# More identity products at the start, a smaller set in the first attention steps, and a later order of transfers

**Profiler page.** How to read it: one execution, slowest core, us unless ns; L and a number is a source line. 1 busy time by engine, 2 the same in 40 slices (tenths; PEclk the granted TensorE clock), 3 DMA queues, 4 the chain that set the end, 5 groups by cost and what they waited for, 6 DMA issues and landing times.

```text
span 843.1 us, 26514 instructions
## 1 busy us (share of the span) xinstructions
PE 787.1 (93%) x9599; PEld 706.6 (84%) x9600; DVE 410.7 (49%) x1396; ACT 502.3 (60%) x1302; POOL 461.9 (55%) x567
## 2 busy tenths in 40 slices
PE   7999889989899889969899999999999999999994
PEld 6999767777777767848899999999999999999993
DVE  3565566888888874969422222222222222222221
ACT  2565357999999974736655545555445555555550
POOL 2333445556656562510376666666666666666653
PEclk9999898999999999979999999999999999999997
DMA  9430101321100001783132333333333223333332
GB/s 309 148 113 19 51 3 60 92 66 38 41 17 12 16 3 57 244 306 157 39 46 46 52 51 51 44 46 49 50 50 47 45 47 51 50 51 44 45 45 26
DMA packets 44088, 57.51 MB, mean 68 GB/s; under 512 B 7744, under 2 KB 37056, under 8 KB 44000
## 3 DMA queue, kind: packets, MB, share of 16 engines
q0 software_dynamic: 17024, 20.25, 15.9%
q1 hardware_dynamic: 24224, 33.70, 12.4%
q10 hardware_dynamic: 2752, 2.37, 0.9%
HBM read 34.60 MB, written 19.41 MB: 64 GB/s over the span
## 4 chain that ended last, share of the span: by engine, by line
PE 51%; DMA 2%; DVE 2%; issue 1%; POOL 0%; DVEq 0%; POOLq 0%
PE ps_h L1399 31%; PE ps_y L1408 15%; PE ps_xt_moe L1389 2%; PE ps_h L1373 1%; DMA out<-y_sb,dest 1%; PE ps_y L173 1%; DMA x_in<-normed_rows,source_i 0%; DVE at_row L1244 0%; POOL out L1159 0%; DVE running L1211 0%; POOL prob_in L1145 0%; DVE work L1225 0%; DVE slot_f L1226 0%; DVE dense L1252 0%; DVE in_tile L1241 0%
## 5 line engine op out<-in xcount | busy, mean ns | idle before, releaser
L1399 PE MATMUL ps_h<-x_t,w_tile 128*128 128x128 f32 x2432 | 284.0, 275 | 0.0
L1399 PEld LDWEIGHTS ps_h<-x_t,w_tile 128*128 128x128 f32 x2432 | 277.6, 192 | 0.1
L1291 DVE TENSOR_TENSOR hidden_t<-gated,ps_h 128x512 f32<-128x512 f32 x76 | 52.4, 689 | 247.1 <-PE ps_h L1399 247.1
L1335 ACT ACTIVATE w_tile<-W 128x1024 f32 x152 | 152.4, 1049 | 24.9 <-issue 24.9
L1408 PE MATMUL ps_y<-W,hidden_t 128*128 x608 | 143.7, 379 | 0.0
L1159 POOL DMA_INDIRECT out<-y_sb,dest x76 | 123.3, 1622 | 32.6 <-issue 25.1
L1329 ACT ACTIVATE x_t<-ps_xt_moe 128x256 f32<-128x256 f32 x76 | 29.2, 384 | 173.9 <-PE ps_xt_moe L1389 173.9
L1145 POOL DMA_INDIRECT prob_in<-prob_rows,prob_at x76 | 76.9, 1012 | 91.5 <-DVE weight L1300 75.7
L1408 PEld LDWEIGHTS ps_y<-W,hidden_t 128*128 128x128 f32 x608 | 109.8, 190 | 11.8
L668 ACT ACTIVATE W<-ring 69x384 f32<-69x384 f32 (+1 forms) x192 | 93.8, 488 | 9.1 <-PE ring L759 7.2
L1115 POOL DMA_INDIRECT x_in<-normed_rows,source x74 | 78.6, 1062 | 24.6 <-issue 22.1
(11 more groups left out here) (182 smaller groups left out, 1364.4 us busy)
## 6 DMA issues: line engine op xcount, KB each, us to landing
W<-w SPq DMA_DIRECT2D x24, 512.0 KB, 5.7
W<-patches SPq DMA_DIRECT2D x19, 384.0 KB, 6.1
out<-store SPq DMA_DIRECT2D x35, 128.0 KB, 1.8
normed_rows<-store SPq DMA_DIRECT2D x35, 128.0 KB, 1.9
c_swap<-c_t SPq DMA_DIRECT2D x32, 69.8 KB, 2.3
rows<-txt ACTq DMA_DIRECT2D x3, 512.0 KB, 19.8
prob_in<-prob_rows,prob_at POOLq DMA_INDIRECT x76, 2.4
out<-y_sb,dest POOLq DMA_INDIRECT x76, 3.9
```

The costliest lines, as they stand in the source:

```text
L1291: dve.tensor_tensor(hidden_t[1 - par][:, :, :].rearrange("p c t -> p (c t)"), gated[:, :], ps_h[1 - par][:, 1, :], ALU.mult).then_inc(hidd ...
L1335: last = act.activation(w_tile[par][:, k, :], W12[k][:, bass.ds(expert * (2 * HID), 2 * HID)], ACT.Copy)
L1399: mm = pe.matmul(ps_h[1 - par][:, half, c * P:(c + 1) * P], w_tile[1 - par][:, k, half * HID + c * P:half * HID + (c + 1) * P], x_t[1 - pa ...
```

**Timings so far.**

- Time, median of 3: 853.1 us (842.66 to 854.84)
- The profiled execution's own time: 844.88 us
- Its span: 843.1 us
- PE busy: 787.1 us (93%)
- ACT busy: 502.3 us (60%)
- POOL busy: 461.9 us (55%)
- DVE busy: 410.7 us (49%)

**Computes.**

```python
h = tok(x)                      # 64 images, 36 patches of 768 values -> 256, class token, positions
h = concatenate([h, txt], 1)    # 1 + 36 + 32 = 69 tokens for each image
h = h + attn(layernorm(h))      # 16 heads of 16; Q and K/V by a 64-wide, normed projection; causal mask
h = h + ffn(layernorm(h))       # gate picks 2 of 8 experts for each token
# attn:
cq  = layernorm(x @ W_dq) * g + b;   Q = cq @ W_uq
ckv = layernorm(x @ W_dkv) * g + b;  K, V = split(ckv @ W_ukv)
out = softmax(mask(Q K^T / sqrt(16))) V @ W_o.T
# ffn, for each of the top 2 experts:
y  += prob * (silu(x @ w1) * (x @ w2)) @ w3
```

**Change tried.** TensorE makes 14 products of 128 columns with the identity at its start, ahead of its wait for `w_down`. SyncE holds back patch tile 1, and with it all that follows in its queue, until patch tile 0 has landed. ScalarE issues only the first text transfer at once, then runs a one-element Square (which brings its table load forward), issues the second text transfer, and spreads the other transfers over its steps. In attention, steps 1 and 2 had three identity products of 256 columns after the scores and four after the second projected half; now steps 0, 1 and 2 have two, one and one after each projected half.

```diff
--- before.py
+++ after.py
@@ -271,7 +271,7 @@
         stats_h_done, mv_h_done, spread_h_done = sem("stats_h_done"), sem("mv_h_done"), sem("spread_h_done")
         squared, spread_z_done = sem("squared"), sem("spread_z_done")
         rstd_done, cn_ready, ct_done, ct_copied = sem("rstd_done"), sem("cn_ready"), sem("ct_done"), sem("ct_copied")
-        c_t_cleared = sem("c_t_cleared")
+        c_t_cleared, table_loaded = sem("c_t_cleared"), sem("table_loaded")
         block = ctx.enter_context(nc.Block())
 
         def steps(body):
@@ -296,6 +296,8 @@
                 if m >= LOADS:
 
                     sp.wait_ge(emb_mm, m - LOADS + 1)
+                if m == 1:
+                    sp.wait_ge(patch_in[0], 16)
                 sp.dma_start(patch_sb[m % LOADS][:, :, :].rearrange("p k t -> p (k t)"),
                              patches[:, m * FK * P:(m + 1) * FK * P]).then_inc(patch_in[m % LOADS], 16)
                 if m == 0:
@@ -347,17 +349,27 @@
         def _(act):
             act.dma_start(w_down_sb[:, :, :], env["w_down"].rearrange("(k p) d -> p k d", p=P)).then_inc(w_down_in, 16)
             texts = txt.rearrange("(t p) d -> p t d", p=P)
-            for q in range(5):
+
+            def load_text(q):
                 part = slice(sum(PARTS[:q]), sum(PARTS[:q + 1]))
                 act.dma_start(rows[:, BODY_TILES + part.start:BODY_TILES + part.stop, 0:D],
                               texts[:, part, :]).then_inc(text_in[q], 16)
-                if q == 0:
+
+            load_text(0)
+            act.wait_ge(consts_ready, 4)
+            act.activation(squares[0][0:1, 0, 0:1], ident[0:1, 0:1], ACT.Square).then_inc(table_loaded, 1)
+            act.wait_ge(table_loaded, 1)
+            load_text(1)
+
+            def body(s, active):
+                if s == 0:
                     act.dma_start(wq_heads[:, :, :], env["w_uq"]).then_inc(heads_in, 16)
                     act.dma_start(wk_heads[:, :, :], env["w_uk"]).then_inc(heads_in, 16)
+                if s == 1:
                     act.dma_start(gamma_sb[:, :], env["gamma"]).then_inc(affine_in, 16)
                     act.dma_start(beta_sb[:, :], env["beta"]).then_inc(affine_in, 16)
-
-            def body(s, active):
+                if s in (2, 5, 8):
+                    load_text((s + 1) // 3 + 1)
                 if s == 3:
                     act.wait_ge(absorbed_done, 1)
                     act.activation(absorbed[:, :, :].rearrange("p h d -> p (h d)"), ps_absorbed[:, :],
@@ -445,9 +457,10 @@
 
         @block.tensor
         def _(pe):
+            pe.wait_ge(consts_ready, 4)
+            fill(pe, ps_emb[1][:, 0:P], ident[:, :], ident[:, :], 14)
             pe.wait_ge(w_down_in, 16)
             pe.wait_ge(center_made, 1)
-            pe.wait_ge(consts_ready, 4)
             for k in range(DK):
                 for j in range(DK):
                     mm = pe.matmul(ps_center[:, k, :], center[:, 0 if j == k else 1, :], w_down_sb[:, j, :],
@@ -787,13 +800,13 @@
 
                 if active(1):
                     scores()
-                if s in (1, 2):
-                    fill(pe, ring[0][:, 0:D], ident[:, :], env["rows"][:, 0, 0:D], 3)
                 if s > NP:
                     pe.wait_ge(masked_done, NP)
                     fill(pe, ps_s[0][:, 0, 0:D], ident[:, :], env["rows"][:, 0, 0:D], 3)
                 if active(0):
                     project(0)
+                if s < 3:
+                    fill(pe, ring[0][:, 0:D], ident[:, :], env["rows"][:, 0, 0:D], 1 if s else 2)
                 if active(3):
                     turn(0)
                 if s > NP:
@@ -802,8 +815,8 @@
                     times_v()
                 if active(0):
                     project(1)
-                if s in (1, 2):
-                    fill(pe, ring[0][:, 0:D], ident[:, :], env["rows"][:, 0, 0:D], 4)
+                if s < 3:
+                    fill(pe, ring[0][:, 0:D], ident[:, :], env["rows"][:, 0, 0:D], 1 if s else 2)
                 if active(3):
                     turn(1)
                     turn(2)
```

**Effect.** Change in run time: -0.54%.

The changed kernel takes 839.66 us (median of 18 runs, 836.38 to 850.65) against 844.53 us for the kernel before in the same sessions (18 runs, 838.32 to 854.84). The ratio is 0.9946, with a 95% interval of 0.992 to 0.9973: a small gain, about 4.9 us by the medians. The 853.1 us that stood ahead of the change was a median of three runs, and the wider sample is 8.6 us lower. All ratios here leave out runs more than 1.5% above the fastest of the same kernel, here the one of 850.65 us, and in e_no14 further down those of 849.01 and 1318.99. The two profiled executions differ by more than the medians, 844.88 and 836.38 us with spans of 843.1 and 834.7 us, so the 8.4 us between the spans is not yet the gain of the change.

What follows compares the result with a forecast made beforehand. TensorE was taken to set the order in both touched stretches, the front and attention. Gains of 2.5 + 5 = 7.5 us, most of which stays, gave a forecast of 845 us, range 835 to 851.

Steps and rivals of the forecast that it cites:

- The early products and the front: Front: 14 products fill TensorE's idle stretch and end half speed; second embedding starts about 2.5 us sooner than 14.37.
- GpSimd's position sum: Front: this sum, over by 13.04 us, must come earlier too; held-back patches leave the transfers room for that.
- The allowance for the early products running past the weights' arrival: Front: the 14 products may outlast TensorE's wait for its first weights and give back 0.5 to 1 us.
- The clock near 103 us: Attention: clock at 0.50 after waits for ScalarE's copies; step 0's products fill them, scores take about 1 us less.
- Moving and cutting the products: Attention step 1: 2.93 us of products leave ScalarE's path, four become one; VectorE's second pair starts about 5 us earlier.
- most of the gain would stay: Whole kernel: of 7.5 us most stays; TensorE, full from the second embedding, keeps the front's gain.
- The way to a slower kernel: Attention steps 1 to 4: eight products for 14 let the clock fall to 0.50; first patches late; 858 us.

Runs made afterwards that it cites:

- e_no14: The changed kernel without its 14 early identity products at TensorE's start; 839.10 us (ten runs), ratio 0.9951 (0.992 to 0.9981).

**Why the prediction was right about the time and partly wrong about its source.**

The forecast was 845 us with a range of 835 to 851, and a gain of 7.5 us of which most stays. The time, 839.66 us, lies in the range; the gain is 4.9 us, and by the interval of the ratio between 2.3 and 6.8. That the time came out within 5.3 us of the forecast is in part luck: the forecast had started from 853.1 us, a median of three runs that a wider sample puts at 844.53, and 844.53 - 7.5 would have been 837.0.

The main cause of the measured outcome, 839.66 us against 844.53, is the place and number of the identity products in attention's steps 1 and 2. With the attention part alone the kernel took 838.92 us, a ratio of 0.9957 (0.9923 to 0.9991) where the whole change has 0.9946. With only steps 1 and 2 changed it had 0.9973 (0.994 to 1.0007), and with only the four products of step 0 added 0.9994 (0.9959 to 1.003). In traces without any fall of the clock in attention, the time from the first projection to the last pair's masking is 202.60 and 202.97 us with the old placement and 200.50 in the one such trace with the new: 2.1 to 2.5 us that belong to the program. With the 0.6 us of the front that is about 3 us, inside the 2.3 to 6.8 of the timed runs; nothing in the traces accounts for the rest of 4.9. Among runs taken together, with a mean granted clock of 0.984 to 0.986, ten of the kernel before took 841.67 to 843.23 us, four with the new attention alone 837.30 to 839.24, and three with only steps 1 and 2 changed 837.82 to 840.04. (An equal mean does not put the low clock at equal places, so this shows the direction and not the size.)

**The early products and the front: forecast 2.5 us, measured 0.6 to 0.8 in two traces with the new front and nothing in the third.** The step that failed is that the second embedding would start about 2.5 us sooner since "GpSimd's position sum [...] must come earlier too". The first embedding and the first four products did nearly double their speed, 4.95 to 2.75 us and 2.18 to 1.09. But the second embedding starts 2.6 us after the start of that sum, in the kernel before (11.77 and 14.37 us) as in the changed one (11.00 and 13.59), and the offset table, issued last of the first four transfers, let the sum start 0.77 us sooner only. The held-back patches stood behind the tables in SyncE's queue all along; ahead of the offset table were the embedding weights of 768 KB, a patch tile of 384 and the first position table of 256, as before. In six traces of the old front the first embedding took between 3.38 and 4.95 us, and the second started 2.6 us after the start of the sum in each, at 13.86 to 14.37 us. With the new front it was 13.59, 13.63 and, with a fall of the clock in the front, 14.55. With the 14 products removed from the changed kernel the second embedding started at 13.15 us and the kernel took 839.10 us, ratio 0.9951: they are not needed for the gain. (In that trace the sum began at 9.53 us, for a reason that the traces don't show, and the slow first embedding, over near 11.8 us, was what held the second.) With the position tables sent first the sum began at 5.88 us, but the patch tile came later, the first embedding ended near 12.05 us, and the second started at 13.38. The allowance for the early products running past the weights' arrival was too small as well: the weights' products began at 7.44 us, 2.3 us after the 5.13 of before, where 0.5 to 1 had been allowed.

**The clock near 103 us: right in the trace at hand, wrong as a rule.** The forecast read the fall to 0.50 as the effect of two waits that come in each execution, and counted on filling them. Two more traces of the unchanged kernel have the same waits; one has a short fall there and one has none, and then its second pair is masked at 109.51 us instead of 112.45. So of the 5.2 us by which the second pair moved against its first projection (14.62 to 9.44 us), 2.9 were a fall that another execution may lack and 2.3 were the products that no longer stand in the path. The Trainium skill, on the page "TensorE: Matmul & The Clock Gate", section "What's actually happening", says of warming up that it is "run-variable": the same kernel has a different number of products at the low clock from run to run, by where the chip's monitor stands when the kernel starts. The traces agree: in three of the unchanged kernel the first embedding, the same work that later takes 2.75 us, took 4.95, 3.61 and 4.67 us. They show the like for falls.

**Moving and cutting the products: right.** The forecast said that those of step 1 stand between the scores and the projection that ScalarE waits for. With no fall, the third pair is masked 116.52 - 97.78 = 18.74 us after the first projection with the old placement and 112.58 - 97.15 = 15.43 with the new one, 3.3 us sooner.

**That most of the gain would stay: about two thirds of it did.** Of those 3.3 us the last pair keeps 2.1 to 2.5. Between the eighth and the tenth pair the whole change took 157.93 - 144.24 = 13.69 us, the new front with the old attention 160.26 - 147.63 = 12.63 and the kernel before 161.31 - 148.07 = 13.24. What engine sets that one long step stays open.

**Why 7.5 us were forecast, 8.4 seen between two traces, and 4.9 timed.** The first trace of before had two falls in attention, which put it 5.1 to 5.4 us over the traces without one; the changed kernel's first trace had none. Over the timed runs that is no property of the change: over the runs that the comparison keeps, the mean granted clock was 0.985 in 27 of the kernel before and 0.983 in 17 of the changed one, and the changed one was still faster, by means of 842.07 and 839.33 us (of two sessions). A fall remains likely after the change: five of six traces with the new placement had one from about 110 us on, and three of five with the old placement had one somewhere in attention. With the products moved and cut, TensorE waits for ScalarE's copy in step 2 for 1.71 to 2.63 us, where it waited for 0.94 with the old placement and no fall. After the wait of 2.62 or 2.63 us the clock fell in all three traces that had it, after 1.71, 1.74 and 1.85 us in two of three. The second trace of the changed kernel had two, and one in the front, and took 843.09 us.

**The way to a slower kernel** that was named, a low clock in steps 1 to 4 with fewer products and late patches, for which 858 us were given without a working, came half true: the clock fell behind the wait of step 2 in those five traces, but that cost 0.8 to 2.1 us where it was the only fall, and the attention stretches of those three traces, 201.27 to 202.59 us, are still no longer than the 202.60 of the old placement without a fall. Patches that come late after the first were not seen: once the second embedding had begun, the front took 83.46 to 83.56 us to the first projection in each of the nine traces without a fall there.

**What stays open.** The new front with the old attention took 838.06 us, ratio 0.9961 (0.993 to 0.9991), more than its 0.6 us of shorter path. Its ten runs had a mean granted clock of 0.988 against 0.985, and at an equal clock it is no faster: six of its runs at 0.989 to 0.991 took 837.53 to 838.22 us and seven of the kernel before 837.20 to 840.86; four at 0.984 to 0.986 took 841.55 to 842.89 and ten of the kernel before 841.67 to 843.23. So its ratio comes from runs that met less of the low clock. Whether the shifted start causes that, or ten runs were lucky, the runs don't tell, and the two parts' gains (0.39% and 0.43%) don't add up to the 0.54% of both.

**What to carry to other kernels.**

Products that only keep TensorE busy belong behind the product that another engine waits for, and no more of them than the wait holds: moving and cutting them was worth more here than the clock that they guarded, though a longer wait, and often a fall of the clock, then followed in step 2. Before work is done to speed up a first stage, look at what its second stage waits for; here a table's transfer ended the wait, and half-speed products had been hidden beside it, though by 0.5 us only (12.50 against 13.04 us). Where the clock falls in one trace, take two or three traces of the same kernel before its price is put into a sum.

**What the runs showed that was not expected.**

- The same idle stretch may or may not be followed by a fall of the clock. TensorE was busy for 1.07 and 1.06 us in two windows of 2 us, and the clock went to 0.65 and then 0.50 in one execution and stayed at 1.00 in another of the same kernel. In two traces of the changed kernel the wait in step 2 was 1.71 and 1.74 us; the clock held after the first and fell after the second.
- The same operation on VectorE, the comparison that makes the mask's table, took 3.48 us in some executions and 4.37 in others. In three traces with the new placement the 0.9 us came back as a longer wait of TensorE in step 2, 2.62 or 2.63 instead of 1.71 to 1.85 us, and a fall of the clock followed each time.
- A fall that meets identity products in the path stretches them too: the first fall of before doubled three of them from 1.56 to 2.93 us. Even so, two falls cost 5.1 to 5.4 us before and 5.1 after the change, and one long fall 2.4 to 2.8 with the old and 1.7 to 2.1 with the new placement, so that a difference in price is not shown.
- The early products may bring a fall about. Two of the four traces with them have a fall in the front, and none of the seven without; that they cause it was not tested. In one of the two they had TensorE at full speed by 7.4 us, and the wait of 2.10 us for the position sum was followed by a clock of 0.50 at 14 to 16 us. The second embedding then took 3.77 us and the first projection started at 99.04 us, 1.2 later than before the change.
